# Shorter lag of the norms in a pre-norm graph block: from three groups to two, with VectorE, ScalarE and TensorE orders rearranged

### What is the reference?

```python
h = relu(layernorm(x))                  # x: 64 batches x 128 levels x 512 nodes, f32
xn = transpose(h, (2, 0, 1))            # node, batch, level
x_norm = xn / maximum(norm(xn, axis=-1), 1e-12)   # unit vector over the 128 levels
mean_sim = einsum('nbl,mbl->nm', x_norm, x_norm) / B
# keep the 153 largest non-self entries of each row -> A
deg = A.sum(axis=0); dinv = rsqrt(deg)
An = dinv[:, None] * A * dinv[None, :]
out = einsum('sd,sbl->dbl', An, einsum('nbl,lo->nbo', xn, adj)) + bias
return x + transpose(out, (1, 2, 0))
```

### What was edited?

`LEAD` becomes 2, and every index that was written as 4 or 5 groups back becomes LEAD + 1 or LEAD + 2. VectorE now multiplies in both unit vectors at the start of a step, ahead of the power of the norms, and runs its Newton operations one after another, with the second statistics behind them; the shift is made for each batch by itself. ScalarE does relu, square and high part of batch 0, then the root, then the same three for batch 1. TensorE sums the squares of both batches ahead of the products of both.

```diff
--- before.py
+++ after.py
@@ -34,7 +34,7 @@
     G = 2
     NS = 4
     NG = B // G
-    LEAD = 3
+    LEAD = 2
     NQ = G * NC + G
     TOP = max(int(N * 0.3), 1)
     EPS = 1e-5
@@ -314,8 +314,8 @@
                             pool.wait_ge(summed, (q - 1) * G - 3 + j)
                         nc.gpsimd.tensor_tensor(squares_lo[:, k], squares[:, k], upper_half(squares, k),
                                                 ALU.subtract).then_inc(square_split[j], 1)
-                    if 0 <= i - 4 < NG:
-                        b, k = (q - 4) * G + j, ((i - 4) * G + j) % 4
+                    if 0 <= i - LEAD - 1 < NG:
+                        b, k = (q - LEAD - 1) * G + j, ((i - LEAD - 1) * G + j) % 4
                         pool.wait_ge(hi_ready, b + 1)
                         nc.gpsimd.tensor_tensor(parts[:, b, 1, :], wide[:, k], parts[:, b, 0, :],
                                                 ALU.subtract).then_inc(lo_ready, 1)
@@ -325,7 +325,7 @@
             with pool.Fori(5, 30, 4) as q:
                 for i in range(5, 9):
                     first_half(q + (i - 5), i)
-            for q in range(33, NG + 4):
+            for q in range(33, NG + LEAD + 1):
                 first_half(q, q)
 
             pool.wait_ge(diagonal_full, 1)
@@ -360,8 +360,7 @@
                 def relu(j):
 
                     b, u = (q - 1) * G + j, (i - 1) % NS
-                    if j == 0:
-                        act.wait_ge(ln_ready, q)
+                    act.wait_ge(ln_ready, (q - 1) * G + j + 1)
                     if i - 1 >= NS:
                         act.wait_ge(wide_ready, b + 1 - NS * G)
                     nc.scalar.activation(h_ring[:, u, j], x_ring[:, u, j], ACT.Relu, bias=shift[:, u, j:j + 1],
@@ -376,23 +375,22 @@
                                          ACT.Square).then_inc(square_ready, 1)
 
                 def hi_part(j):
-                    b = (q - 4) * G + j
+                    b = (q - LEAD - 1) * G + j
                     act.wait_ge(wide_ready, b + 1)
-                    nc.scalar.activation(parts[:, b, 0, :], wide[:, ((i - 4) * G + j) % 4],
+                    nc.scalar.activation(parts[:, b, 0, :], wide[:, ((i - LEAD - 1) * G + j) % 4],
                                          ACT.Copy).then_inc(hi_ready, 1)
 
-                new, old = 0 <= i - 1 < NG, 0 <= i - 4 < NG
+                new, old = 0 <= i - 1 < NG, 0 <= i - LEAD - 1 < NG
                 if new:
                     relu(0)
+                    square(0)
+                if old:
+                    hi_part(0)
                 if i < NG + LEAD:
                     act.wait_ge(power_ready, q + 1)
                     nc.scalar.activation(root[:, i % 2], power[:, q], ACT.Sqrt).then_inc(root_ready, 1)
                 if new:
-                    square(0)
                     relu(1)
-                if old:
-                    hi_part(0)
-                if new:
                     square(1)
                 if old:
                     hi_part(1)
@@ -511,9 +509,9 @@
                                       (newton_a, newton_b, newton_c), q + 1)
 
                 def unit_vectors(j):
-                    b, u = (q - 4) * G + j, (i - 4) % NS
+                    b, u = (q - LEAD - 1) * G + j, (i - LEAD - 1) % NS
                     dve.wait_ge(bcast_ready, b + 1)
-                    if i - 4 >= 2:
+                    if i - LEAD - 1 >= 2:
                         dve.wait_ge(lo_ready, b - 3)
                     nc.vector.scalar_tensor_tensor(out=wide[:, (u * G + j) % 4], in0=h_ring[:, u, j], scalar=XN_SCALE,
                                                    in1=bank[j][:], op0=ALU.mult, op1=ALU.mult).then_inc(wide_ready, 1)
@@ -522,6 +520,9 @@
                 if i < NG:
                     dve.wait_ge(mean_ready, q + 1)
                     add_eps = nc.vector.tensor_scalar_add(power[:, q, var_cols], mean_var[:, i % 4, :, 1], EPS)
+                if i >= LEAD + 1:
+                    unit_vectors(0)
+                    unit_vectors(1)
                 if LEAD <= i < NG + LEAD:
 
                     dve.wait_ge(summed, (q - LEAD + 1) * G)
@@ -531,31 +532,30 @@
                                                 1e-24).then_inc(power_ready, 1)
                 elif live:
                     add_eps.then_inc(power_ready, 1)
-                if i + 1 < NG:
+                if i > 0 and i + 1 < NG:
                     bn_stats(q + 1, i + 1, 0)
                 if live:
                     dve.wait_ge(root_ready, q + 1)
-                    newton[0]()
+                    for part in newton[:3]:
+                        part()
+                    newton[3]().then_inc(inv_ready, 1)
+                    dve.wait_ge(inv_ready, q + 1)
+                def make_shift(j):
+                    at = G * NC + j
+                    nc.vector.scalar_tensor_tensor(out=shift[:, i % NS, j:j + 1], in0=mean_var[:, i % 4, j, 0:1],
+                                                   scalar=-1.0, in1=inv[:, i % NS, at:at + 1], op0=ALU.mult,
+                                                   op1=ALU.mult).then_inc(ln_ready, 1)
+
+                if i < NG:
+                    make_shift(0)
+                if i == 0:
+                    make_shift(1)
+                    bn_stats(q + 1, i + 1, 0)
                 if i + 1 < NG:
                     bn_stats(q + 1, i + 1, 1).then_inc(stats_ready, 1)
-                if live:
-                    newton[1]()
-                if i >= LEAD + 1:
-                    unit_vectors(0)
-                if live:
-                    newton[2]()
-                if i >= LEAD + 1:
-                    unit_vectors(1)
-                if live:
-                    newton[3]().then_inc(inv_ready, 1)
-                if i + 1 < NG:
                     dve.wait_ge(stats_ready, q + 2)
-                if live:
-                    dve.wait_ge(inv_ready, q + 1)
-                if i < NG:
-                    nc.vector.scalar_tensor_tensor(out=shift[:, i % NS], in0=mean_var[:, i % 4, :, 0], scalar=-1.0,
-                                                   in1=inv[:, i % NS, var_cols], op0=ALU.mult,
-                                                   op1=ALU.mult).then_inc(ln_ready, 1)
+                if 0 < i < NG:
+                    make_shift(1)
                 if i + 1 < NG:
                     for j in range(G):
                         last = nc.vector.bn_aggr(mean_var[:, (i + 1) % 4, j], stats[:, (i + 1) % 2, j])
@@ -582,7 +582,7 @@
             dve.wait_ge(s_w_in, 32)
             nc.vector.tensor_reduce(w_t[:, 0:1], w[:], axis=AX_X, op=ALU.max,
                                     apply_absolute_value=True).then_inc(w_first_max, 1)
-            for q in range(NG, NG + 3):
+            for q in range(NG, NG + LEAD):
                 first_half(q, q)
 
 
@@ -599,7 +599,7 @@
             nc.vector.tensor_copy(w_hi[:], w[:]).then_inc(dve_step, 1)
             dve.wait_ge(dve_step, 5)
             nc.vector.tensor_tensor(w_lo[:], w[:], w_hi[:], ALU.subtract).then_inc(w_split_ready, 1)
-            first_half(NG + 3, NG + 3)
+            first_half(NG + LEAD, NG + LEAD)
 
 
             at = 5
@@ -872,10 +872,10 @@
             def first_half(q, i):
                 def broadcast(j):
 
-                    b, r = (q - 4) * G + j, (i - 1) % NS
+                    b, r = (q - LEAD - 1) * G + j, (i - 1) % NS
                     if j == 0:
                         pe.wait_ge(inv_ready, q)
-                    if i - 4 >= 1:
+                    if i - LEAD - 1 >= 1:
                         pe.wait_ge(wide_ready, b - 1)
                     for c in range(NC):
                         k = j * NC + c
@@ -902,13 +902,14 @@
                     last.then_inc(summed, 1)
 
                 for j in range(G):
-                    if 0 <= i - 4 < NG:
+                    if 0 <= i - LEAD - 1 < NG:
                         broadcast(j)
                 for j in range(G):
                     if 0 <= i - 2 < NG:
                         sum_squares(j)
-                    if 0 <= i - 5 < NG:
-                        gram_step((q - 5) * G + j, i - 5 == NG - 1 and j == G - 1)
+                for j in range(G):
+                    if 0 <= i - LEAD - 2 < NG:
+                        gram_step((q - LEAD - 2) * G + j, i - LEAD - 2 == NG - 1 and j == G - 1)
 
             def gram_step(b, final):
                 pe.wait_ge(lo_ready, b + 1)
@@ -953,7 +954,7 @@
             pe.wait_ge(w_split_ready, 1)
             for b in range(FIRST):
                 project(b)
-            first_half(NG + 4, NG + 4)
+            first_half(NG + LEAD + 1, NG + LEAD + 1)
             for b in range(FIRST, 4):
                 project(b)
```

### Where does the old version spend its time?

How to read it: one execution, slowest core, us unless ns; L and a number is a source line. 1 busy time by engine, 2 the same in 40 slices (tenths; PEclk the granted TensorE clock), 3 DMA queues, 4 the chain that set the end, 5 groups by cost and what they waited for, 6 DMA issues and landing times.

```text
span 370.9 us, 11057 instructions
## 1 busy us (share of the span) xinstructions
PE 350.4 (94%) x3266; PEld 234.5 (63%) x3266; DVE 244.7 (66%) x699; ACT 238.8 (64%) x402; POOL 214.8 (58%) x205
## 2 busy tenths in 40 slices
PE   2289999999999999999999999999999999999997
PEld 0268888887878788899997444444444444444444
DVE  4888888888888855799947455454545545455442
ACT  1999999988989894388879534444344443444440
POOL 0589999999999998310303545344443534444330
PEclk9999999999999999999999999999999999999999
DMA  6353344333343106000000365666655676657633
GB/s 230 117 171 117 114 127 153 116 113 117 126 153 113 57 2 227 2 2 3 4 4 2 113 204 195 193 201 226 197 197 186 212 226 180 207 181 224 223 116 113
DMA packets 26594, 50.64 MB, mean 137 GB/s; under 512 B 1744, under 2 KB 2128, under 8 KB 26576
## 3 DMA queue, kind: packets, MB, share of 16 engines
q1 hardware_dynamic: 26576, 50.40, 41.5%
HBM read 33.62 MB, written 16.78 MB: 136 GB/s over the span
## 4 chain that ended last, share of the span: by engine, by line
PE 91%; ACT 3%; DMA 3%; DVE 2%; issue 0%; SPq 0%; DVEq 0%
PE gram L1016 11%; PE gram L1017 11%; PE gram L1018 11%; PE gram L918 10%; PE bank L882 8%; PE gram L923 6%; PE gram L925 6%; PE cross L920 4%; PE own_bank L1017 4%; PE own_bank L1018 4%; PE own_bank L1016 4%; DMA x_ring<-in_x_dram 3%; PE bank L948 2%; PE bank L947 2%; PE bank L946 2%; PE small L901 2%
## 5 line engine op out<-in xcount | busy, mean ns | idle before, releaser
L340 POOL TENSOR_TENSOR parts<-wide,parts 128x512 f32 x64 | 74.1, 1160 | 100.7 <-ACT parts L418 100.7
L418 ACT ACTIVATE parts<-wide 128x512 f32 (+1 forms) x64 | 40.5, 633 | 84.4 <-DVE wide L826 84.4
L837 DVE SCALAR_TENSOR_TENSOR h_ring<-gram,out_scale,x_ring 128x512 f32<-128x512 f32 x48 | 36.1, 751 | 63.4 <-PE gram L1018 61.0
L320 POOL TENSOR_TENSOR parts<-wide,parts 128x512 f32 (+1 forms) x64 | 75.4, 1181 | 4.3 <-ACT parts L381 4.3
L918 PE MATMUL gram<-parts 128*128 (+4 forms) x256 | 76.5, 300 | 0.0
L315 POOL TENSOR_TENSOR squares_lo<-squares 128x512 f16<-128x512 f32 x64 | 68.0, 1062 | 11.9 <-ACT squares L375 11.9
L1016 PE MATMUL gram<-an_hi,parts 128*128 128x512 f16 x192 | 72.8, 379 | 0.5 <-ACT parts L414 0.5
L1017 PE MATMUL gram<-an_hi,parts 128*128 128x512 f16 x192 | 72.8, 379 | 0.0
L1018 PE MATMUL gram<-an_lo,parts 128*128 128x512 f16 x192 | 72.8, 379 | 0.0
L920 PE MATMUL cross<-parts 128*128 (+1 forms) x256 | 56.1, 219 | 0.0
L367 ACT ACTIVATE h_ring<-x_ring,shift,inv 128x512 f32<-128x512 f32 x64 | 51.1, 799 | 4.4 <-DVE shift L556 4.4
(11 more groups left out here) (157 smaller groups left out, 687.5 us busy)
## 6 DMA issues: line engine op xcount, KB each, us to landing
x_ring<-in_x_dram SPq DMA_DIRECT2D x63, 512.0 KB, 4.0
out_dram<-h_ring SPq DMA_DIRECT2D x31, 512.0 KB, 3.0
x_ring<-in_x_dram SPq DMA_DIRECT2D x2, 256.0 KB, 2.8
out_dram<-h_ring SPq DMA_DIRECT2D x1, 256.0 KB, 2.0
out_dram<-h_ring SPq DMA_DIRECT2D x2, 128.0 KB, 1.7
w<-in_adj_dram SPq DMA_DIRECT2D x1, 64.0 KB, 5.9
bias_t<-in_L_gnn_bias_dram SPq DMA_DIRECT2D x1, 0.5 KB, 7.1
```

The lines of the kernel that those rows point to most:

```text
L320: nc.gpsimd.tensor_tensor(parts[:, b, 1, :], wide[:, k], parts[:, b, 0, :], ALU.subtract).then_inc(lo_ready, 1)
L340: nc.gpsimd.tensor_tensor(parts[:, b, 1, :], wide[:, k], parts[:, b, 0, :], ALU.subtract).then_inc(xw_lo, 1)
```

### What were the times without the change?

| | |
|---|---|
| time, median of 3 runs | 371.32 us (371.11 to 373.5) |
| profiled execution | 372.7 us, span 370.9 us, granted clock 0.999 |
| PE busy | 350.4 us (94%) |
| DVE busy | 244.7 us (66%) |
| ACT busy | 238.8 us (64%) |
| POOL busy | 214.8 us (58%) |
| POOL busy from 32 to 140 us | 108.0 of 108 us |
| PE, DVE, ACT busy from 75 to 140 us | 64.3, 51.4, 59.0 of 65 us |

### Faster or slower?

Run time stayed within half a per cent, up by 0.43%.

The changed kernel takes 373.27 us (median; 372.34 to 375.27) against 371.66 us (371.02 to 373.5) for the kernel before, both in 22 runs. The ratio is 1.0043, with a 95% interval of 1.0029 to 1.0056: slower by 0.4%, about 1.6 us. The two profiled executions took 374.36 and 372.7 us, each about 1.1 us above its median, so they can be compared.

The account below looks back on a forecast made before the run. GpSimd was taken to bound the first half at 4.23 us a group. About 2.4 us gained at start and drain, less 0.5 us at the start and 0.8 us over the steps, gave 1.1 us, so 370.2 us; range 367.0 to 375.8 us.

Parts of the forecast that it names:

- "within 1%": Whole kernel: time within 1% of the kernel before, chance 0.60; faster by over 1% 0.14, slower by over 1% 0.26.
- GpSimd bounds the steps before: First half, up to about 157 us: GpSimd's subtractions leave no idle time from 28 to 138 us, 4.23 us a group.
- VectorE's step with the Newton operations one after another: VectorE's step: unit vectors and statistics 2.5 us, Newton 0.9 us, the rest about 0.9 us, together 4.3 us.
- GpSimd's two waits in the drain: Drain: GpSimd idles 1.69 and 1.75 us for the cast after the unit vectors; one of these gaps should go.
- 0.03 us a step on top: Steady steps: VectorE's step, level with GpSimd's, might cost 0.03 us more over 28 steps, giving back 0.8 us.
- The rival named in the prediction: First half: that loop becomes longest, 0.22 x 28 = 6.2 us lost less 1.9 us gained; slower by over 1%, chance 0.26.
- the 0.9 us for VectorE's small operations: VectorE's step: power, shifts, aggregation, epsilon and the waits between them take about 0.9 us.
- the 0.7 and 0.5 us at the start: Start: residuals beginning one group sooner save some 0.7 us; ScalarE's square directly following its own relu costs some 0.5 us.

### Why was the prediction wrong?

The forecast was 370.2 us, faster by 0.4%; measured was 373.27 us against 371.66 us, slower by 0.4%. The range of 367.0 to 375.8 us holds the time, and "within 1%" was the likeliest outcome; the direction was wrong.

**Main cause.** TensorE's steps became longer without any more work, because GpSimd's split of the squares of each group's second batch now ends only just before TensorE sums them. In the kernel before it ended 1.14 to 1.48 us ahead, in the changed kernel 0.06, 0.06, 0.21 and 0.55 us ahead in the four steps of a turn of the loop (its body holds four steps). Behind the first two, TensorE's starts at the borders between batches of products, and between products and broadcasts, lie 0.11 to 0.15 us apart instead of 0.06 us; a turn grows from 16.92 to 17.43 us, and from batch 5 to batch 56 that is 3.5 us. This is shown by the changed kernel with GpSimd's splits cut to half of the nodes and the other engines' work as it was: the splits end 0.25 to 0.56 us ahead, the gaps inside a turn go back to 0.06 us, a turn takes 16.87 us and the kernel 369.38 us, 1.3% less than the changed one. That run also takes load off GpSimd, but GpSimd's load does not set the longer turn: its work takes 16.92 us of the 17.43 us. The Trainium skill, TensorE: Matmul & The Clock Gate, in the table at its head, says that TensorE has a queue of 64 instructions and pulls weight loads ahead of matmuls in flight. Gaps that close when releases come earlier are compatible with an engine that lives on such a lead; the depth itself no run here shows.

**What delays the split.** In the kernel before GpSimd was full (108.0 of 108 us busy from 32 to 140 us) and began this split 1.5 to 1.8 us after ScalarE's square had ended. In the changed kernel it begins 0.16 us after the square in three steps of four: the square is late, not GpSimd's queue. The trace shows the path: VectorE's unit vectors, which wait for TensorE's broadcasts, now stand ahead of its power of the norms; ScalarE's root waits for that power and stands ahead of the second relu and square; then come the split, TensorE's sums, its products and its next broadcasts but one. In one step of the turn no link of this loop has slack, and it closes in 8.43 us for two steps, 4.2 us a step. No run changed VectorE's or ScalarE's order alone, so which of the two, or the lag itself, costs most is not shown.

**What was right.** That GpSimd bounds the steps before. That VectorE's step with the Newton operations one after another would be about level with GpSimd's 4.23 us: 4.3 us was forecast, 4.20 to 4.25 us measured in the steps in which it waits for nothing. That one of GpSimd's two waits in the drain would nearly go: 1.69 us became 0.26 us. Since the other grew from 1.75 to 2.01 us, the two together gave 1.2 us and not the 1.7 us of the forecast.

**The step that failed.** The prediction took the longest single engine as the length of a step and allowed 0.03 us a step on top, 0.8 us in all. Measured were 0.14 us a step, 3.5 us in 25.5 groups. What it left out is the loop through all four engines and TensorE's part in it. TensorE needs 4.12 us a step, and a stall of 0.35 to 0.5 us at the end of a turn once it no longer runs far ahead, so some 16.9 us a turn. With GpSimd at 16.92, VectorE at 16.87 and TensorE at 16.9 us and the slack between them taken away, each waits for the others' small delays. No single engine's work sets the longer turn, as two runs show. With VectorE's statistics cut by 0.3 us a step the turn fell only to 17.33 us, and its wait for TensorE's broadcasts rose from 4.2 to 10.8 us. With one of 14 products left out per batch, 1.3 us a turn, it fell only to 17.15 us and the time by 2.5 us, and TensorE then waited for GpSimd's second split in three steps of four.

The rival named in the prediction, a loop over inverse root, broadcast, unit vectors, power, root and Newton of 4.45 us a step, came nearest. The loop that closed shares its broadcasts, unit vectors, power and root, but goes on by relu, square, split and sums; the step measured 4.36 us and the time 373.27 us, against the rival's 375.6 us. The 4.45 us, the 0.9 us for VectorE's small operations and the 0.7 and 0.5 us at the start stood there without rows that show them.

**The gain at the start was made of larger parts.** Forecast were 0.7 us less 0.5 us, so 0.2 us. Measured, GpSimd's first low part came 5.7 us earlier. Of these, about 2 us are two splits that the shorter lag moves from the start to the end. The other 3.2 us were there at its very first subtraction (8.26 instead of 11.50 us), from the first step, which the prediction passed over: the statistics of the second group, which wait for its load, no longer stand ahead of the first shift, nor the second root ahead of the first square. Some 1.2 us of the 3.2 may be chance, since the load ended later in the trace of the kernel before (statistics from 6.65 us without a wait, 7.82 us before). VectorE's part of this alone, put into the kernel before, was worth 1.3 us (371.49 us, ratio 0.9966). By 32 us GpSimd had lost 2.4 us of the 3.2 us again in longer waits, so 0.8 us was left. The first two batches of products came while TensorE ran at half pace: its broadcasts took 1.97 us, later 1.04 us, and 4.8 us went by for 2.84 us of products. The kernel before had the same slow broadcasts, but with its longer lag GpSimd did not wait for them. With zeros multiplied in the pauses before them the broadcasts took 1.09 us and batch 5 came 2.3 us earlier; by the medians the time fell by 0.6 us, inside the uncertainty.

**TensorE's order was not to blame.** Sums ahead of both batches' products, put alone into the kernel before, gave 372.41 us, ratio 1.0006; put back in the changed kernel, 384.17 us, since the power of the norms then waits for the second sums in every step. It is what a lag of two needs. But it is not free of consequence: alone, in the kernel before, it already brings the end of the second split from 1.14 to 1.48 us down to 0.22 to 0.56 us ahead of its sums.

**What stays open.** Why the late release shows as gaps ahead of products and broadcasts that come microseconds later, rather than as one wait, was not isolated; nor what TensorE's stall at the end of a turn consists of.

### What carries over to other kernels?

When the engine that bounds a loop is full, a shorter lag between stages buys only fill and drain, once, and pays with slack in every step. Before cutting it, add up a whole turn of the loop for each engine, stalls at its end included, and then follow the path from one engine to the next and back: here three engines and that path were level within 2%, and the step came out longer than any of them. And read the first steps by themselves: statistics that wait for a load ahead of the first shift cost 1.3 us here, about as much as the shorter lag won in the drain (1.2 us).

### What did the runs show of the hardware?

- TensorE's stall at the end of a loop turn is not fixed. In the kernel before, broadcasts started every 4.11 to 4.13 us for six steps early on (27.66 to 52.38 us), the end of a turn at 40.02 us among them, with no stall; from 73 us on one in four started 0.45 to 0.47 us after the last product instead of 0.05 us, half of it put down to "issue". In the changed kernel it is 0.49 to 0.57 us from 42 us on, with GpSimd's shorter split 0.35 us at 107 us.
- TensorE's short gaps follow how early the release comes. In the changed kernel the first product of a batch started 0.12 to 0.15 us after the last one of the batch before where GpSimd's split had ended 0.06 us ahead of the sums, and 0.06 us after it where the split had ended 0.21 us ahead or more.
- The granted clock reads 1.00 in every stretch, the start too, while the same eight broadcasts took 1.97 us at 17.29 us and 1.04 us at 24.32 us. Products of 384 columns started 0.32 us apart at 20 us and 0.16 us apart at 26 us, a factor of two, which is what lies between the levels of 1.2 and 2.4 GHz; TensorE had stood idle for 1.77 us before the slow broadcasts and had worked without a pause since their start before the fast ones. With zeros multiplied in the pauses the broadcasts at 17.25 us took 1.09 us. The Trainium skill, TensorE: Matmul & The Clock Gate, Part 1, says that the idle engine runs at half rate and that activity lifts it; the durations agree, the clock column does not show it.
